# Channel maps and polynomials of eight node tiles at a time, and one-hots one batch ahead

### Which function is being tuned?

```python
# layer 0, behind the sums msg0 [n, 64], msg1 [n, 64, 3]
A0 = msg0 @ W_lin0
A1 = jnp.einsum('ncx,cd->ndx', msg1, W_lin1)
vv = jnp.sum(A1 * A1, -1)
B0 = Wc0[:, 0] * A0 + Wc0[:, 1] * A0 * A0 + Wc0[:, 2] * vv + Wc0[:, 3] * A0 ** 3 + Wc0[:, 4] * A0 * vv
B1 = (Wc1[:, 0] + Wc1[:, 1] * A0 + Wc1[:, 2] * A0 * A0 + Wc1[:, 3] * vv)[..., None] * A1
o0 = B0 @ WB0 + sc0
o1 = jnp.einsum('ncx,cd->ndx', B1, WB1) + sc1
...
# layer 1
feat_src = (features @ W_src).reshape(n, HEADS, HEAD_DIM)
msgs = feat_src[src]
sums = jax.ops.segment_sum(msgs, dst, num_segments=n)
```

### What was edited?

In `aggregate`, ScalarE makes the one-hots of batch 0 ahead of the loop, and in the loop those of batch t + 1 ahead of `leave` of batch t. `contract` is written anew for groups of eight node tiles, the last group with one. Tiles 0 to 3 of a group take the lower 64 partitions, tiles 4 to 7 the upper 64, so that each of ScalarE's and VectorE's instructions between the two maps covers 128 partitions by 512 columns. The channel maps read halves of the transposed rows (64 of the partitions) in place of zero-padded weights. GpSimd's copy of the sums is gone; the transposes read them in place. The polynomials' last step and the output's first half are ordered anew, and two tiles of a half share an output instruction. Lines taken out of `contract` are left out below.

```diff
@@ -805,9 +805,11 @@
                                      ).then_inc(S["sel"], 1)
 
             def body(t, b, i, left):
-                one_hot(t, b, i)
+                if not (isinstance(t, int) and t == NB2 - 1):
+                    one_hot(t + 1, (b + 1) % 4, i)
                 leave(t, b, i, left)
 
+            one_hot(0, 0, 0)
             eras(a, body)
             for b in range(4):
                 a.wait_ge(e_sem[b], 16 * 21)
@@ -1139,7 +1141,7 @@
 def contract(nc, k, tag):
...
+    names = ["w", "skip0", "skip1", "tr", "at", "lin", "a", "sq", "c", "b", "out", "o"]
     es, s = scope(nc, [tag + n for n in names])
     with es:
         S = {n: s[tag + n] for n in names}
@@ -1147,154 +1149,186 @@
         def sb(name, shape):
             return es.enter_context(nc.sbuf_tensor(tag + name, shape, F32))
...
+        def pt(name, shape):
+            return es.enter_context(nc.psum_tensor(tag + name, shape, F32))
+        NQ = (NT + 7) // 8
+        skip = [sb(f"skip{b}", [P, 8, D]) for b in range(2)]
+        wl = sb("wl", [P, 2, C])
+        wb = sb("wb", [P, 2, C])
+        c0 = sb("c0", [P, 5])
+        c1 = sb("c1", [P, 4])
+        aT = [sb(f"aT{h}", [P, 2, 512]) for h in range(2)]
+        A = sb("A", [P, 2, 4, 512])
+        sq = sb("sq", [P, 2, 3, 512])
+        vv = sb("vv", [P, 512])
+        q0 = sb("q0", [P, 512])
+        q1 = sb("q1", [P, 512])
+        B = sb("B", [P, 2, 4, 512])
+        psT = pt("psT", [P, 2, 512])
+        psL = pt("psL", [P, 4, 512])
+        psO = pt("psO", [P, 2, 512])
         block = es.enter_context(nc.Block())
         skips = [S["skip0"], S["skip1"]]
...
+        sides = (slice(0, C), slice(C, P))
+        def four(g, h):
+            return range(8 * g + 4 * h, min(8 * g + 4 * h + 4, NT))
+        def halves(g):
+            return [h for h in range(2) if four(g, h)]
+        def parts(g):
+            return range((len(four(g, 0)) + 1) // 2)
+        def shape(g):
+            return slice(0, C * len(halves(g))), slice(0, P * len(four(g, 0)))
         @block.sync
         def _(sp):
...
+            for h in range(2):
+                for q in range(2):
+                    sp.dma_start(wl[sides[h], q, :], k.w["W_lin1" if h or q else "W_lin0"]).then_inc(S["w"], 16)
+                    sp.dma_start(wb[sides[h], q, :], k.w[f"WB{q}"]).then_inc(S["w"], 16)
+                sp.dma_start(c0[sides[h], :], k.w["Wc0"]).then_inc(S["w"], 16)
+                sp.dma_start(c1[sides[h], :], k.w["Wc1"]).then_inc(S["w"], 16)
+            for g in range(NQ):
+                reach(sp, S["o"], 2 * (g - 1))
+                n = min(8, NT - 8 * g)
+                sp.dma_start(skip[g % 2][:, 0:n, :], tiles(k.skip[8 * g * P:(8 * g + n) * P, :])
+                             ).then_inc(skips[g % 2], 16)
         @block.tensor
         def _(pe):
...
+            pe.wait_ge(S["w"], 16 * 12)
+            def turn(g, h):
+                reach(pe, S["at"], 2 * g + h)
+                for j, t in enumerate(four(g, h)):
+                    for q in range(2):
+                        ins = nc.tensor.transpose(psT[:, q, j * P:(j + 1) * P], k.acc[:, t, q * P:(q + 1) * P],
+                                                  k.ident[:, :])
                 ins.then_inc(S["tr"], 1)
...
+            def maps(g, h):
+                pe.wait_ge(S["at"], 2 * g + h + 1)
+                reach(pe, S["a"], g)
+                reach(pe, S["sq"], g)
+                cols = shape(g)[1]
                 for n in range(4):
...
+                    ins = nc.tensor.matmul(psL[sides[h], n, cols], wl[sides[n % 2], n // 2, :],
+                                           aT[h][sides[n % 2], n // 2, cols], start=True, stop=True)
                 ins.then_inc(S["lin"], 1)
...
+            def out(g, jj):
+                pe.wait_ge(S["b"], g + 1)
+                reach(pe, S["o"], 2 * g + jj)
+                for j in (2 * jj, 2 * jj + 1):
+                    for n in range(4):
+                        for h in halves(g):
+                            if j < len(four(g, h)):
+                                ins = nc.tensor.matmul(psO[:, h, j % 2 * D + n * C:j % 2 * D + (n + 1) * C],
+                                                       B[sides[h], g % 2, n, j * P:(j + 1) * P],
+                                                       wb[sides[h], min(n, 1), :], start=True, stop=True)
                 ins.then_inc(S["out"], 1)
...
+            for g in range(NQ + 1):
+                if g < NQ:
+                    for h in halves(g):
+                        turn(g, h)
+                    for h in halves(g):
+                        maps(g, h)
+                if g >= 1:
+                    for jj in parts(g - 1):
+                        out(g - 1, jj)
         @block.scalar
         def _(a):
...
+            def leave(g, h):
+                a.wait_ge(S["tr"], 2 * g + h + 1)
+                reach(a, S["lin"], 2 * (g - 1) + h + 1)
+                cols = shape(g)[1]
+                for q in range(2):
+                    ins = nc.scalar.activation(aT[h][:, q, cols], psT[:, q, cols], ACT.Copy)
+                ins.then_inc(S["at"], 1)
+            def mapped(g):
+                a.wait_ge(S["lin"], 2 * g + len(halves(g)))
+                reach(a, S["b"], g - 1)
+                rows, cols = shape(g)
+                for n in range(1, 4):
+                    ins = nc.scalar.activation(sq[rows, g % 2, n - 1, cols], psL[rows, n, cols], ACT.Square)
+                ins.then_inc(S["sq"], 1)
+                for n in range(4):
+                    ins = nc.scalar.activation(A[rows, g % 2, n, cols], psL[rows, n, cols], ACT.Copy)
+                ins.then_inc(S["a"], 1)
+            for g in range(NQ):
+                for h in halves(g):
+                    leave(g, h)
+                mapped(g)
         @block.vector
         def _(v):
...
+            v.wait_ge(S["w"], 16 * 12)
             chain = Count(S["c"])
             def step(ins):
...
                 chain.inc(ins)
                 v.wait_ge(chain.sem, chain.value())
...
+            def stt(out, in0, scalar, in1, op0, op1):
+                return nc.vector.scalar_tensor_tensor(out=out, in0=in0, scalar=scalar, in1=in1, op0=op0, op1=op1)
+            def polynomials(g):
+                rows, cols = shape(g)
+                b = g % 2
+                a0, w, p0, p1 = A[rows, b, 0, cols], vv[rows, cols], q0[rows, cols], q1[rows, cols]
+                def of(c, n):
+                    return c[rows, n:n + 1]
+                v.wait_ge(S["sq"], g + 1)
+                step(nc.vector.tensor_tensor(w, sq[rows, b, 0, cols], sq[rows, b, 1, cols], ALU.add))
+                chain.inc(nc.vector.tensor_tensor(w, w, sq[rows, b, 2, cols], ALU.add))
+                if g >= 1:
+                    finish(g - 1, 0)
+                v.wait_ge(S["a"], g + 1)
+                reach(v, S["out"], 2 * (g - 1))
+                chain.inc(nc.vector.tensor_scalar(p0, a0, of(c0, 3), of(c0, 1), ALU.mult, ALU.add))
+                step(nc.vector.tensor_scalar(p1, a0, of(c1, 2), of(c1, 1), ALU.mult, ALU.add))
+                chain.inc(nc.vector.tensor_tensor(p0, p0, a0, ALU.mult))
+                step(nc.vector.tensor_tensor(p1, p1, a0, ALU.mult))
+                chain.inc(stt(p0, w, of(c0, 4), p0, ALU.mult, ALU.add))
+                step(stt(p1, w, of(c1, 3), p1, ALU.mult, ALU.add))
+                chain.inc(stt(p0, p0, of(c0, 0), a0, ALU.add, ALU.mult))
+                step(stt(B[rows, b, 1:4, cols], p1.unsqueeze(1).broadcast_to([p1.shape[0], 3, p1.shape[1]]), of(c1, 0),
+                         A[rows, b, 1:4, cols], ALU.add, ALU.mult))
+                stt(B[rows, b, 0, cols], w, of(c0, 2), p0, ALU.mult, ALU.add).then_inc(S["b"], 1)
+                v.wait_ge(S["b"], g + 1)
+            def finish(g, jj):
+                v.wait_ge(S["out"], 2 * g + jj + 1)
+                v.wait_ge(skips[g % 2], 16 * (g // 2 + 1))
+                for h in halves(g):
+                    n = min(2, len(four(g, h)) - 2 * jj)
+                    j = 4 * h + 2 * jj
+                    ins = nc.vector.tensor_tensor(k.acc[:, 8 * g + j:8 * g + j + n, 0:D],
+                                                  psO[:, h, 0:n * D].rearrange("p (t d) -> p t d", d=D),
+                                                  skip[g % 2][:, j:j + n, :], ALU.add)
+                ins.then_inc(S["o"], 1)
+            for g in range(NQ + 1):
+                if g < NQ:
+                    polynomials(g)
+                if g >= 1:
+                    for jj in parts(g - 1):
+                        if jj >= 1 or g == NQ:
+                            finish(g - 1, jj)
+            v.wait_ge(S["o"], 2 * (NQ - 1) + 1)
 def batch_norm(nc, k, tag, gammas, betas, vectors):
```

(26 more changed lines are left out.)

### What did one profiled run look like?

One profiled execution on the slowest core, in us unless ns is written; L12 is line 12 of the kernel. 1 busy time (PEld: TensorE's weight loads), 2 busy tenths in 40 slices (PEclk: granted clock), 3 DMA queues, 4 the chain that ended last, 5 costly groups with the idle time before them and its releaser, 6 DMA issues. The chain is left out here.

```text
span 6574.0 us, 97985 instructions
## 1 busy us (share of the span) xinstructions
PE 4676.7 (71%) x21541; PEld 3228.5 (49%) x21542; DVE 4090.6 (62%) x8902; ACT 3160.7 (48%) x9054; POOL 3549.0 (54%) x3656
## 2 busy tenths in 40 slices
PE   0699999999998756666666267777773367777770
PEld 0477777777776634444444244444441244444440
DVE  2466666666667553333333658888888678878888
ACT  0677777777772234444444244444443334444441
POOL 1145554454440027766665047777774177777753
PEclk8899999999995677777777678878786677878775
DMA  7333333333320034444443145555551155545432
GB/s 224 109 72 74 76 74 73 74 75 73 72 68 26 16 88 132 132 123 123 123 124 91 48 122 141 142 142 141 142 144 32 58 139 140 140 136 138 135 109 82
DMA packets 679075, 686.14 MB, mean 104 GB/s; under 512 B 458391, under 2 KB 546681, under 8 KB 676846
## 3 DMA queue, kind: packets, MB, share of 16 engines
q0 software_dynamic: 171984, 482.58, 26.4%
q1 hardware_dynamic: 384493, 181.43, 10.5%
q10 hardware_dynamic: 122336, 19.67, 1.6%
HBM read 625.13 MB, written 65.79 MB: 105 GB/s over the span
## 5 line engine op out<-in xcount | busy, mean ns | idle before, releaser
L938 POOL DMA_INDIRECT c0rows<-rows,c0idx x880 | 837.8, 952 | 848.9 <-DVE c0prod L1094 591.8
L965 ACT ACTIVATE c0selk<-c0sel,c0sh 128x128 f32<-128x128 f32 x3520 | 1076.6, 388 | 395.7 <-PE c0psA L1037 395.7
L732 POOL DMA_INDIRECT g1rows<-rows,g1idx x880 | 831.9, 945 | 540.3 <-issue 248.6
L1558 POOL DMA_INDIRECT g3rows<-sender_rows,g3idx x880 | 842.7, 958 | 415.2 <-issue 227.8
L1558 POOL DMA_INDIRECT g2rows<-sender_rows,g2idx x880 | 845.9, 961 | 376.6 <-issue 235.4
L765 PE MATMUL g1psA<-g1rows,g1sel 128*128 128x257 f32 x1760 | 563.4, 490 | 461.9 <-ACT g1sel L804 453.0
L842 DVE TENSOR_TENSOR acc<-acc,g1psA 128x257 f32 x880 | 372.3, 423 | 812.2 <-PE g1psA L765 737.1
L1037 PEld LDWEIGHTS c0psA<-c0prod,c0selk 128*128 128x128 f32 x5280 | 727.8, 191 | 45.4
L1037 PE MATMUL c0psA<-c0prod,c0selk 128*128 128x128 f32 x5280 | 731.1, 275 | 0.0
L765 PEld LDWEIGHTS g1psA<-g1rows,g1sel 128*128 128x128 f32 x1760 | 427.0, 252 | 584.7 <-issue 434.7
L1584 PE MATMUL g3psA<-g3rows,g3sel 128*128 128x272 f32 x1760 | 644.5, 504 | 14.9 <-DVE g3rows L1776 9.5
(11 more groups left out here) (408 smaller groups left out, 7763.4 us busy)
## 6 DMA issues: line engine op xcount, KB each, us to landing
g2bc<-dst_rows SPq DMA_DIRECT2D x55, 512.0 KB, 4.0
g3bc<-dst_rows SPq DMA_DIRECT2D x55, 512.0 KB
g1f<-in_edge_attr SPq DMA_DIRECT2D x83, 320.0 KB, 4.2
c0rows<-rows,c0idx POOLq DMA_INDIRECT x880
g1rows<-rows,g1idx POOLq DMA_INDIRECT x880, 2.8
g2rows<-sender_rows,g2idx POOLq DMA_INDIRECT x880
g3rows<-sender_rows,g3idx POOLq DMA_INDIRECT x880
rbf_steps<-prep_extra ACTq DMA_DIRECT2D x7, 1024.0 KB
```

What stands on the lines that cost most here:

```text
L732: g.indirect_dma_start(rows[b][:, u, 0:D], None, k.table, bass.IndirectOffsetOnAxis(ap=idx[b][:, u:u + 1], axis=0)).then_inc(r_sem[b], 16)
L938: g.indirect_dma_start(rows[b][:, u, :], None, k.table, bass.IndirectOffsetOnAxis(ap=idx[b][:, u:u + 1], axis=0)).then_inc(g_sem[b], 16)
L965: ins = nc.scalar.activation(selk[:, q % 2, u, y, :], sel[b][:, 2 * q + u, :], ACT.Copy, scale=sh[b][:, 2 * q + u, y:y + 1])
L1558: g.indirect_dma_start(rows[b][:, u, 0:TW], None, k.sender_rows, bass.IndirectOffsetOnAxis(ap=idx[b][:, u:u + 1], axis=0)).then_inc(gas[b] ...
```

### What were the times without the change?

| what | us |
|---|---|
| median of 3 runs (6573.28 to 6576.12) | 6575.4 |
| the profiled execution's own time | 6575.88 |
| its span in the trace | 6574.0 |
| TensorE busy in it | 4676.7 |
| VectorE busy | 4090.6 |
| GpSimd busy | 3549.0 |
| ScalarE busy | 3160.7 |

### What did the forecast say?

Matmul engine bounds the contraction: 172 us matmul work plus stops, loading and draining, about 210 us, saving 55 to 75; GpSimd's gathers then bound layer 1, saving 88. Together about 155 us: 6420 us, range 6375 to 6475.

### What happened to the run time?

The edit saved 3.6% of the run time.

The kernel took 6336.4 us (median of 8 runs, 6333.34 to 6340.03) against 6575.2 us before: a ratio of 0.9638, with a 95% interval of 0.9628 to 0.9649. That is 239 us less. The change is faster, by more than was forecast.

What follows compares the result with a forecast made beforehand.

Steps and rivals of the forecast that it cites:

- TensorE is the limit of the contraction: Contraction: the matmul engine sets the pace, busy 226 us and idle 37.5 us, about 264 us for 49 node tiles.
- The output matmuls stay at their present occupancy of 0.25 us: Contraction: the 392 output matmuls keep their cost, 96.4 / 392 = 0.25 us each.
- The transposes stay: Contraction: the 98 transposes keep their present occupancy, 33.6 us in all.
- 52 maps of 512 columns at 0.8 us, 42 us: Contraction: 392 channel-map matmuls of 128 columns become 52, nearly all 512 wide, taking 42 us in place of 96.
- Waits of 37 us: Contraction: seven groups stop twice for ScalarE, about 2.5 us a group; loading weights and draining polynomials, perhaps 20 us.
- the stage can fall only by about 88 us: Layer 1's sum: one-hots' wait leaves the loop, then GpSimd's gathers limit; about 1.0 us saved in each of 88 batches.
- The way to the other side: Contraction: seven serial groups take 315 us; evictions hold layer 1's matmuls, no gain there; about 6630 us; slower: 0.03.

### Why was the prediction too cautious?

The forecast was 6420 us, in a range of 6375 to 6475 us; the kernel took 6336 us. Of the two savings that it adds up, layer 1's held and the contraction's was far too small: about 55 us forecast, 138.8 us measured.

**Main cause of the measured outcome.** The contraction fell from 261.4 to 122.6 us, because TensorE, which set its pace, needs 79.4 us of busy time there and not 226.4 us. Three things made that.

(1) Matmuls on different halves of the 128 partitions run at the same time. With the two halves' output matmuls put one behind the other, and nothing else altered, the outputs' busy time rose from 33.2 to 60.0 us and the kernel from 6336.4 to 6361.1 us. With the channel maps put back on all 128 rows with zero padding, still 512 columns wide, theirs rose from 23.7 to 45.1 us and the kernel to 6352.2 us. Together that is 48 us of busy time, and not all of the overlap: both runs kept some. Inside a burst at a clock of 0.50, output records start one every 0.213 us on one half and two every 0.213 us on both.

(2) The granted clock rose: 0.50 all through the contraction before, 0.68 on average after. A burst of 32 output records took 3.68 us at 0.50 and 2.00 us at 1.00.

(3) The work comes in fewer, longer bursts, and each burst costs a start and an end. Before, eight output records took 1.97 us, of which 8 x 0.213 us is 1.71 us. The transposes show it alone, at 0.50 both times (TensorE's timeline, before and then after; columns: start, length from first to last record, instruction, count):

```profile
2106.28 0.69 PE L1207 MATMUL t0psT<-ident,t0sums 128*128 128x128 f32 x2
```

```profile
2030.57 1.97 PE L1212 MATMUL t0psT<-ident,acc 128*128 128x128 f32 x8
```

For the outputs an estimate from these bursts gives the shares. Twelve bursts of 32 and one of eight without any overlap would take about 12 x 7.1 + 1.94 = 87 us at 0.50, where 32 x 0.213 + 0.26 is 7.1 us; with the overlap they take 12 x 3.68 + 1.94 = 46 us at 0.50; they measured 33.2 us. So of the 63 us saved about 9 go to fewer bursts, 41 to the overlap and 13 to the clock, if the clock is counted last. No run held the clock fixed, so the shares over the whole stage stay an estimate.

The Trainium skill states the first of the three, in "TensorE: Matmul & The Clock Gate", Part 3 on packing small matmuls by row and column tiles: matmuls on distinct row groups run concurrently. The runs agree, with a factor of 1.70 for a whole burst of outputs at either clock. The Trainium skill's "TensorEngine Tiling (Array Packing)", Theoretical Speedup, gives up to 2 for a dimension of at most 64; the outputs reached 2 inside a burst (22 records in 2 us against 11 with the halves in turn) and 1.70 over a whole one.

**"TensorE is the limit of the contraction": right.** Its busy time fell by 147.0 us and the stage by 138.8 us, while its idle time there stayed at about 40 us, now a third of the stage.

**"The output matmuls stay at their present occupancy of 0.25 us": this is the step that failed.** It held 96.4 us of the sum, and they measured 33.2 us, 0.085 us each; that is 63 us of the some 90 us by which the contraction's sum of about 210 us was too high. Count and shape of the records stayed, but the occupancy was taken from bursts of eight at 1.2 GHz, all on the same 64 partitions. The diff showed the two halves alternating in the innermost loop; the forecast gave overlap of the halves no more than 20 us (a saving of 75 us in place of 55), and it kept the clock as it was.

**"The transposes stay": too high as well**, 33.6 us forecast, 22.5 us measured, on the same 98 records. Most of that is the longer bursts, 1.97 us for eight where four pairs took 4 x 0.69 = 2.76 us at the same clock; all twelve bursts and the last pair at 0.50 would take 24.3 us, so the higher clock gave only some 2 us.

**"52 maps of 512 columns at 0.8 us, 42 us": wrong twice.** The rows count 104 records, two for each matmul, so 392 had to become 104 and not 52; each cost 0.23 us of busy time, 23.7 us in all. Nor does width by itself save what the forecast gave it. At 0.50, map records of 128 columns start 0.213 us apart inside a burst (before: 2107.709, 2107.923 and 2108.136 us), and records of 512 columns where nothing overlaps 0.853 us apart (with the maps on all 128 rows: 1989.794 and 1990.647 us), four times as much; 392 of the one take as long as 98 of the other. What the wider form saved of itself is the starts of bursts. So the maps on all rows measured 45.1 us, near the forecast by accident: the clock and the overlap of the two output halves brought them there.

**Waits of 37 us (two stops a group for ScalarE to empty a transpose bank, start and drain): right in size, in part by luck.** TensorE was idle for 40.1 us. The stops for the transposes' copies took 9.5 us, where the forecast had 17.5 us, and the weights 11.9 us; the largest wait, 17.4 us for VectorE to empty the output's buffer for the next half, is not in the forecast.

**Layer 1 (the forecast's "layer two"), "the stage can fall only by about 88 us", because gathers 1.25 us apart are next: right, mechanism and size.** With the one-hots moved alone the kernel took 6490.3 us, 84 us less. In the full change the stage fell by 83.1 us, and GpSimd now starts a gather every 1.25 us throughout, with no wait for matmuls.

**The way to the other side** (groups as one serial chain of some 45 us, evictions behind the one-hots holding the matmuls so that layer 1 gains nothing) didn't happen: map bursts of neighbouring groups start 15.9 us apart (2019.69 and 2035.61 us), and layer 1 did gain 83.1 us; in a batch at 2905 us ScalarE is idle for 6.27 us before it empties the attribute products, so it doesn't hold the matmuls there. The 45 us had no row behind them.

**Not foreseen at all: 19.6 us in layer 3**, whose code is the same. They follow the contraction's code: a shorter layer 3 is present in every run with the new one (1111 to 1114 us between first and last gather), absent with the one-hots alone (1131.4 us). VectorE's wait ahead of its first score instruction of a batch, before and then after (columns: engine, line, releaser; us in total, times, longest):

```profile
DVE g3z L1708 <- issue: 44.9, 16, 4.3
```

```profile
DVE g3z L1742 <- issue: 26.7, 12, 2.5
```

18.2 us of wait with no releaser in the profile went away. The page's DMA queue for instructions carried 223 packets before and 135 after, and 222 with the one-hots alone, so instruction loading may be it; no run tested that, and it stays open. Layer 2, whose code is the same too, became 6.4 us longer. There the same kind of wait at the same instruction (26.0 us) went away as well, but its wait for gathered rows rose from 23.5 to 62.9 us; why is open too.

### What carries over to other kernels?

When a contraction has 64 rows, put two independent pieces on the two halves of the partitions and alternate them in the innermost loop: here the order alone was worth 25 us. An occupancy read from a row holds only for that row's clock, burst length and neighbours, so before it is carried into a new form, look at what clock the stage was granted and at what is to stand next to what. Count in the same unit on both sides: a row counts records, and here a matmul left two of them. A wait removed from one engine is worth no more than the distance to the next engine's own pace, and that can be read beforehand from a stretch in which that engine ran without waits.

### What did the hardware show that was not expected?

TensorE with records on it for 45.27 of 50 us stayed at 0.50 of its clock for the whole contraction before; with 78.36 of 112 us it was granted 0.68. In both kernels the clock fell from 1.00 to 0.50 in the pause for the weights ahead of the stage, and only after the change did it rise again within the stage. So in these two stages the share of busy time didn't tell which would get the higher clock.

Alternating halves gave the same factor of 1.70 for a burst at both clock levels, and 2 inside it (22 records in 2 us against 11 with the halves in turn), for matmuls that each load new weights. Strict alternation is not needed for overlap: with the maps' order 0, 2, 1, 3 in place of 0, 1, 2, 3, records still started in pairs, 13 ns apart.

A layer whose code was not touched became 19.6 us shorter when an earlier layer's code was replaced, and 17.8 to 20.1 us shorter in the four other runs with the new code; another untouched layer became 6.4 us longer.
